# A two-layer transformer on eight cores: layer normalisation moved to GpSimd, one weight stream moved to SyncE's queue, and the scan's projections issued one chunk ahead

## Chip, cores and metric

The kernel runs on all 8 cores of one Trainium2 chip. Each core computes one batch element of 2048 tokens with its own copy of every weight, and no core talks to another. The metric is the device time of the slowest core in microseconds (us).

## What is computed

```python
def _layernorm(x, eps=1e-5):
    return (x - mean(x)) / sqrt(var(x) + eps)
x = L0_attn_x                                   # (8, 2048, 1024), one batch element a core
# layer 0
xn = _layernorm(x)
x = x + causal_softmax_attention(xn, Wq, Wk, Wv) + moe8_top2_swiglu(xn, W1, W2, W3)   # DFF 4096, 8 experts
# layer 1
xn = _layernorm(x)
#   L1_attn: xnorm = layernorm(xn)*g + b; q,k,v = xnorm @ W_qkv; gate = sigmoid(xn @ W_gate) / mean
#            q = relu(q*gate)**2 + eps, k likewise; causal linear attention (a running sum of k v^T
#            and of k, 16 heads of 64), divided by q.(sum of k); then @ W_proj
x = x + L1_attn(xn) + moe8_top2_swiglu(xn, w_gate, w_up, w_down) + shared_swiglu(xn, sw_gate, sw_up, sw_down)
```

## The kernel before

The residual stream `xres` stays in SBUF as 16 tiles of 128 tokens x 1024, in f32. All other data live in one SBUF array, `arena`, that a first-fit allocator hands out in regions. The phases run one after the other: `ln_phase` of layer 0, `attn0`, `moe` with DFF 4096 (here moe0), `ln_phase` of layer 1, `gate_phase`, `moe` with 1408 columns (moe1), `swiglu`, `scan_phase`.

**Order and waits.** `Prog.emit` appends one instruction to its engine's list, so each engine (TensorE, VectorE, ScalarE, GpSimd, SyncE) runs its own instructions strictly in the order in which the Python code emits them. `Prog.dma` puts a transfer on the queue of the engine that issues it (sync, gpsimd or scalar); each queue has eight semaphores in rotation, so a transfer waits until the one eight before it on the same queue has landed. What an instruction waits for is worked out from buffers: the last writer of what it reads, and all readers and the writer of what it overwrites. A group of matmuls (`mm_group`) signals only with its last one. `build` (L117) writes the waits as instructions of their own (L125), one for each pair of semaphore and count that this engine has not passed yet, sorted by the semaphore's name and then by count. A region that the allocator hands out again carries the counts of everything that ever read it, so the first transfer into a region that was used in moe0 has more than a thousand waits ahead of it, and each is an instruction on the issuing engine's queue.

**ln_phase (L422).** For each of the 16 tiles: VectorE takes the statistics (two `bn_stats`, `bn_aggr`, a copy of the mean), ScalarE takes the square root, VectorE the reciprocal (L458) and then the normalised tile (L462 in layer 0, L468 in layer 1). In layer 1 VectorE goes on to a second normalisation with gain and bias (L473 to L494, `gb` is loaded from `consts` on SyncE's queue) and a cast (L501). Then `trans_batch` has TensorE transpose eight 128x128 blocks and VectorE copy them to `xnT` (L347). VectorE's copy of tile t stands before the statistics of tile t+1 in its list. On GpSimd's list, in layer 0, the loads of `Wk` and `Wv` (8 + 8 slabs) stand ahead of everything in `ln_phase`; in layer 1 the load of `Wgate` follows it.

**moe0 (L731).** For each of 8 experts the tokens are taken in two halves (`ch` 0 and 1). In `ch` 0 the weights `W1` and `W2` come from HBM in f32 and are cast to bf16 by GpSimd's transfers, and SyncE writes the bf16 tiles back to HBM (`w1bf`, `w2bf`); in `ch` 1 they are read back, `w1bf` on GpSimd's queue (L787), `w2bf` on ScalarE's (L789). The tiles sit in a ring of four pairs (`wbuf`). `W3` is handled alike (L850 to L859) in a ring of eight.

**scan_phase (L967).** 16 chunks of 128 tokens. The parts of a chunk `ch`, in the order in which the code emits them:

- two groups of 24 + 3 matmuls 128x512 (L1030, L1035) for q, k and v, into three banks; VectorE's gating and squaring after the first group (L1043 to L1054) and after the second (L1059 to L1067); ScalarE copies v (L1071);
- `prefetch_chunk(ch+1)`: two loads on SyncE's queue, eight transposes and VectorE's copy to `xncT`;
- transposes of q and of k into one bank, each with VectorE's copy (L347);
- 32 VectorE copies of the running sums to `kvblk` and `ksblk` (L1084, L1089);
- 16 matmuls 128x128 for the scores, in rounds of three over the three banks (L1098), each followed by VectorE's multiplication with the mask (L1107), so a round waits for the multiplications of the round before;
- scores times v plus q times the running sums (L1114 to L1131); VectorE's division (L1139 to L1146, 16 heads one by one);
- k times v for the running sums (L1154, L1161) and their addition (L1169, L1174);
- transposes of the output, the projection (16 + 2 matmuls 128x512, L1182, L1187) and the addition to `xres` (L1193).

Chunks alternate between two sets of buffers and banks (`gi`).

Of the kernel before, what the change touches and what calls it, by code (L numbers as in the profile page):

```python
# [421 lines left out]
def ln_phase(c, layer):  # L422
    p, ar, T, TT = c.p, c.ar, c.T, c.TT
# [15 lines left out]
    for t in range(TT):  # L439
# [10 lines left out]
        m = scr.f32(0, 128, 1553, 1554)  # L450
        r = scr.f32(0, 128, 1554, 1555)
# [7 lines left out]
               reads=[Bscr], writes=[Bscr])  # L459
        xn = scr.bf(0, 128, 0, 1024)  # L460
        if layer == 0:
            p.emit("vector", lambda v, t=t, xn=xn, m=m, r=r: v.tensor_scalar(  # L462
                out=xn, in0=c.xres(t), scalar1=m, scalar2=r,
                op0=ALU.subtract, op1=ALU.mult),
                   reads=[c.Bx[t], Bscr], writes=[Bscr])
        else:
            xf = scr.f32(0, 128, 512, 1536)
            p.emit("vector", lambda v, t=t, xf=xf, m=m, r=r: v.tensor_scalar(  # L468
                out=xf, in0=c.xres(t), scalar1=m, scalar2=r,
                op0=ALU.subtract, op1=ALU.mult),  # L470
                   reads=[c.Bx[t], Bscr], writes=[Bscr])
            for hb in range(2):
                p.emit("vector", lambda v, bn6=bn6, xf=xf, hb=hb: v.bn_stats(  # L473
                    bn6[:, 6 * hb:6 * (hb + 1)], xf[:, 512 * hb:512 * (hb + 1)]),
                       reads=[Bscr], writes=[Bscr])
            p.emit("vector", lambda v, bn6=bn6, mv=mv: v.bn_aggr(mv, bn6),
                   reads=[Bscr], writes=[Bscr])
            sd2 = scr.f32(0, 128, 1551, 1552)
            r2 = scr.f32(0, 128, 1552, 1553)
            p.emit("scalar", lambda s, sd2=sd2, mv=mv: s.activation(  # L480
                sd2, mv[:, 1:2], AF.Sqrt, bias=np.float32(EPS), scale=1.0),
                   reads=[Bscr], writes=[Bscr])
            p.emit("vector", lambda v, r2=r2, sd2=sd2: v.reciprocal(r2, sd2),
                   reads=[Bscr], writes=[Bscr])
            xm = scr.f32(0, 128, 1560, 2584)
            p.emit("vector", lambda v, xm=xm, xf=xf, mv=mv, r2=r2: v.tensor_scalar(
                out=xm, in0=xf, scalar1=mv[:, 0:1], scalar2=r2,
                op0=ALU.subtract, op1=ALU.mult),
                   reads=[Bscr], writes=[Bscr])
            p.emit("vector", lambda v, xm=xm, gb=gb: v.tensor_mul(  # L490
                xm, xm, gb.f32(0, 128, 0, 1024)),
                   reads=[Bscr, gb.buf], writes=[Bscr])
            gi = t % 2
            p.emit("vector", lambda v, xm=xm, gb=gb, gi=gi: v.tensor_add(  # L494
                xnrm.bf(0, 128, 1024 * gi, 1024 * (gi + 1)), xm,
                gb.f32(0, 128, 1024, 2048)),
                   reads=[Bscr, gb.buf], writes=[xnrmb[gi]])
            p.dma("sync", c.xnorm_hbm[128 * t:128 * (t + 1), :],
                  xnrm.bf(0, 128, 1024 * gi, 1024 * (gi + 1)),
                  reads=[xnrmb[gi]], writes=[c.Bxn[t]])  # L500
            p.emit("vector", lambda v, xn=xn, xf=xf: v.tensor_copy(xn, xf),  # L501
                   reads=[Bscr], writes=[Bscr])
# [228 lines left out]
def moe(c, xnT, dff, wg, wu, wd, router_w, sigma_scale, bias, name):  # L731
    p, ar, T, TT = c.p, c.ar, c.T, c.TT
# [23 lines left out]
    for e in range(NE):  # L756
# [4 lines left out]
        for ch in range(nch):  # L761
            t0 = CH * ch
            for j in range(nj):
# [12 lines left out]
                if nch > 1 and dff == DFF0:  # L776
# [7 lines left out]
                        p.dma("sync", c.w2bf[e * nj + j], wb2.bf(0, 128, 0, 1024),  # L784
                              reads=[wb2.buf], writes=[c.Bw2bf[e * nj + j]])
                    else:
                        p.dma("gpsimd", wb1.bf(0, 128, 0, 1024), c.w1bf[e * nj + j],  # L787
                              reads=[c.Bw1bf[e * nj + j]], writes=[wb1.buf], war=[wb1.buf])
                        p.dma("scalar", wb2.bf(0, 128, 0, 1024), c.w2bf[e * nj + j],  # L789
                              reads=[c.Bw2bf[e * nj + j]], writes=[wb2.buf], war=[wb2.buf])  # L790
# [176 lines left out]
def scan_phase(c):  # L967
# [43 lines left out]
                         xncb[gi]) for d in range(DT)], 6 + gi,  # L1011
                    xncT.bf(0, 128, 1024 * gi, 1024 * (gi + 1)), xncTb[gi])

    if min(TT, nch_lim) > 0:
        prefetch_chunk(0)
    for ch in range(min(TT, nch_lim)):
        gi = ch % 2
        B0 = 3 * gi
        TB = 6 + gi
        q2, k2, vv = q2A[gi], k2A[gi], vvA[gi]  # L1020
        q2T, k2T, at, outc, outT, dsc = (q2TA[gi], k2TA[gi], atA[gi], outcA[gi],
                                         outTA[gi], dscA[gi])
        gap = gtc.bf(0, 128, 1024 * gi, 1024 * (gi + 1))
        gbuf = gtcb[gi]
        for half in range(2):
# [31 lines left out]
            else:  # L1057
# [12 lines left out]
                for s3 in range(2):  # L1070
# [1 line left out]
                        vv.bf(0, 128, 512 * s3, 512 * (s3 + 1)),  # L1072
                        c.P[B0 + 1 + s3][:, 0:512], AF.Copy, bias=0.0, scale=1.0),
                           reads=[c.BP[B0 + 1 + s3]], writes=[vv.buf])
        if ch + 1 < min(TT, nch_lim):
            prefetch_chunk(ch + 1)
        trans_batch(c, [(q2.bf(0, 128, 128 * d, 128 * (d + 1)), q2.buf)
                        for d in range(DT)], TB, q2T.bf(0, 128, 0, 1024), q2T.buf)
        trans_batch(c, [(k2.bf(0, 128, 128 * d, 128 * (d + 1)), k2.buf)
                        for d in range(DT)], TB, k2T.bf(0, 128, 0, 1024), k2T.buf)  # L1080
        for hp in range(NH // 2):
            for odd in range(2):
                hh = 2 * hp + odd
# [9 lines left out]
        for rnd in range(6):  # L1093
# [12 lines left out]
            for i, hh in enumerate(heads):  # L1106
                p.emit("vector", lambda v, hh=hh, i=i, B0=B0, at=at: v.tensor_mul(  # L1107
                    at.bf(0, 128, 128 * hh, 128 * (hh + 1)),
                    c.P[B0 + i][:, 0:128],
                    c.maskA.bf(0, 128, 0, 128)),  # L1110
                       reads=[c.BP[B0 + i], c.maskA.buf], writes=[at.buf])
        for half in range(2):
            bank = B0 + half
            mms = [(lambda t, hh=8 * half + i, i=i, bank=bank, at=at, vv=vv: t.matmul(  # L1114
# [265 lines left out]
```

How the kernel before makes its waits and increments, by code:

```python
        def run(e_obj, eng):  # L120
            k = known[eng]
            for waits, fn, inc in self.recs[eng]:
                for (s, cnt) in waits:
                    if k.get(s, -1) < cnt:
                        e_obj.wait_ge(self.sems[s], cnt)
                        k[s] = cnt
                ins = fn(e_obj)
                if inc is not None:
                    s, amt = inc
                    ins.then_inc(self.sems[s], amt)
```

## Time and profile before

| | |
|---|---|
| median of 3 runs | 11109.81 us (10406.79 to 11320.89) |
| the profiled execution | 10401.44 us; span of its slowest core 10399.9 us |
| spans of the eight cores | 10336.1 to 10399.9 us |
| TensorE busy | 8741.4 us (84%), VectorE 2286.0 us (22%), ScalarE 1141.0 us (11%), GpSimd 853.5 us (8%) |
| chain of work that ended last | PE 76%, DMA 9%, DVE 8%, issue 5%, ACT 1% |

In the views PE is TensorE, DVE VectorE, ACT ScalarE, POOL GpSimd and SP SyncE. A "start us, us" row gives the start and the length of a run of like instructions from the start of the span, then the engine, the line, the operation, its shape, the count, and in brackets how long the engine stood idle before it and what ended that. PEclk is the clock granted to TensorE as a share of 2.4 GHz.

### The profile page before, as it was taken

How to read it: one execution, taken by the hardware profiler on the slowest of the kernel's cores; microseconds unless marked ns; L12 is line 12 of the kernel's file. 1: busy time of each engine (PE TensorE's matmuls, PEld its weight loads, DVE VectorE, ACT ScalarE, POOL GpSimd, SP SyncE). 2: the span in 40 equal slices, each digit the busy share in tenths (PEclk: the TensorE clock that was granted, in tenths of full speed). 3: DMA queues.
4: the chain of work that ended last, by engine and by line, in shares of the span. 5: the costliest groups of instructions: out<-in, count | busy, mean ns of one | idle time of the engine just before them, and what ended most of it. 6: DMA issues, size and time to landing. Idle time of an engine off the chain costs nothing.

```text
span 10399.9 us, 132327 instructions; the slowest of 8 cores (10336.1 to 10399.9 us)
## 1 busy us (share of the span) xinstructions
PE 8741.4 (84%) x40939; PEld 3986.9 (38%) x41720; DVE 2286.0 (22%) x4339; ACT 1141.0 (11%) x1859; POOL 853.5 (8%) x1615
## 2 busy tenths in 40 slices
PE   5689999999999999999999990388888888996555
PEld 3444444444444444444444440133333333442222
DVE  2221121112111111111111115311111111222444
ACT  1220111111111111111111110100100000110000
POOL 0011010010010100100101100011111001000000
PEclk9899999999999999999999995699999999997666
DMA  2066374582663744836737530133333333233001
GB/s 57 1 113 143 103 158 117 130 172 79 151 152 97 156 127 120 174 86 143 161 95 149 139 97 23 35 51 55 56 55 52 50 50 55 45 78 88 11 9 39
DMA packets 499376, 954.89 MB, mean 92 GB/s; under 512 B 59776, under 2 KB 59792, under 8 KB 498576
## 3 DMA queue, kind: packets, MB, share of 16 engines
q0 software_dynamic: 213440, 418.02, 25.5%
q10 hardware_dynamic: 156960, 285.81, 9.6%
q1 hardware_dynamic: 128304, 242.55, 6.5%
q8 instruction: 368, 6.03, 0.2%
q14 instruction: 304, 2.49, 0.1%
HBM read 1073.08 MB, written 223.87 MB: 125 GB/s over the span
## 4 chain that ended last, share of the span: by engine, by line
PE 76%; DMA 9%; DVE 8%; issue 5%; ACT 1%; DVEq 0%; POOL 0%; POOLq 0%; SPq 0%; ACTq 0%
PE P L801 44%; PE P L875 20%; DMA arena<-w_down 3%; PE P L1255 3%; DMA arena<-W 3%; PE P L1030 2%; DMA w3bf<-arena 1%; PE P L1294 1%; DVE xres L902 1%; PE P L337 1%; PE P L1182 1%; PE P L625 1%; DVE arena L1146 1%; DVE arena L1107 1%; PE P L566 1%
## 5 line engine op out<-in xcount | busy, mean ns | idle before, releaser
L801 PE MATMUL P<-arena 128*128 128x512 bf16 x21567 | 4765.5, 381 | 390.2 <-DMA arena<-w_gate 319.8
L801 PEld LDWEIGHTS P<-arena 128*128 128x128 bf16 x22016 | 2160.0, 98 | 2992.3 <-issue 421.6
L875 PE MATMUL P<-arena 128*128 128x512 bf16 x10792 | 2488.9, 386 | 181.4 <-DVE xres L902 64.2
L875 PEld LDWEIGHTS P<-arena 128*128 128x128 bf16 x11008 | 1080.3, 99 | 1588.9 <-issue 391.4
L822 DVE SCALAR_TENSOR_TENSOR arena<-P,arena 128x512 bf16<-128x512 f32 x1024 | 768.5, 750 | 2769.8 <-PE P L801 2720.7
L817 ACT ACTIVATE arena<-P,arena 128x512 f32<-128x512 f32 x1024 | 704.3, 688 | 4776.3 <-PE P L801 2809.3
L902 DVE SCALAR_TENSOR_TENSOR xres<-P,arena,xres 128x512 f32<-128x512 f32 x512 | 366.5, 747 | 2482.8 <-PE P L889 1881.3
L114 POOL DMA_DIRECT2D arena<-W x768 | 406.6, 533 | 1856.8 <-PE P L801 1262.9
L834 DVE TENSOR_TENSOR arena<-arena,P 128x512 bf16<-128x512 f32 x352 | 241.9, 687 | 1235.6 <-PE P L801 1221.1
L337 PE MATMUL P<-arena 128*128 128x128 bf16 x904 | 99.6, 280 | 434.7 <-DVE arena L501 233.5
L830 ACT ACTIVATE arena<-P 128x512 f32<-128x512 f32 x352 | 210.2, 597 | 1977.8 <-PE P L801 1334.5
L1255 PE MATMUL P<-arena 128*128 128x512 bf16 x1379 | 305.4, 381 | 6.8 <-DMA arena<-sw_gate 5.1
L114 POOL DMA_DIRECT2D arena<-w1bf x256 | 137.6, 540 | 1997.0 <-PE P L801 1985.7
L1030 PE MATMUL P<-arena 128*128 128x512 bf16 x752 | 204.5, 430 | 99.5 <-DVE arena L1054 76.6
L337 PEld LDWEIGHTS P<-arena 128*128 128x128 bf16 x904 | 75.9, 125 | 456.2 <-issue 456.0
L1255 PEld LDWEIGHTS P<-arena 128*128 128x128 bf16 x1408 | 138.4, 98 | 173.7 <-issue 9.4
L1294 PE MATMUL P<-arena 128*128 128x512 bf16 x690 | 164.8, 391 | 30.6 <-DMA arena<-swdbf 11.0
L114 POOL DMA_DIRECT2D arena<-w_gate x176 | 94.3, 536 | 933.4 <-PE P L801 860.9
L1030 PEld LDWEIGHTS P<-arena 128*128 128x128 bf16 x768 | 79.8, 108 | 222.8 <-issue 160.1
L1098 PE MATMUL P<-arena 64*128 64x128 bf16 x256 | 62.6, 261 | 113.9 <-DVE arena L1107 73.5
L930 PE MATMUL P<-arena 128*128 128x512 bf16 x250 | 63.8, 404 | 98.3 <-DMA arena<-Wgate 75.5
L566 PE MATMUL P<-arena 128*128 128x128 bf16 x1024 | 88.7, 257 | 55.8 <-ACT arena L572 36.7
(135 smaller groups left out, 2377.4 us busy)
## 6 DMA issues: line engine op xcount, KB each, us to landing
arena<-W POOLq DMA_DIRECT2D x768, 256.0 KB, 5.7
arena<-w3bf ACTq DMA_DIRECT2D x768, 256.0 KB, 2.7
w1bf<-arena SPq DMA_DIRECT2D x256, 256.0 KB, 4.3
w2bf<-arena SPq DMA_DIRECT2D x256, 256.0 KB, 4.2
w3bf<-arena SPq DMA_DIRECT2D x256, 256.0 KB, 8.2
arena<-w1bf POOLq DMA_DIRECT2D x256, 256.0 KB, 3.0
arena<-w2bf ACTq DMA_DIRECT2D x256, 256.0 KB, 2.7
arena<-w_gate POOLq DMA_DIRECT2D x176, 256.0 KB, 3.8
```

Source lines behind the costliest of these rows:

```text
L114: self.emit(eng, lambda e: e.dma_start(dst, src), reads=reads, writes=writes, war=war, sem=s, amt=16, extra_waits=waits)
L337: lambda t, dst=dst, src=src: t.transpose(dst, src, c.ident.bf(0, 128, 0, 128)),
L801: [(lambda t, d=d, t0=t0, si=si, wb=wb, bank=bank: t.matmul(c.P[bank][:, 0:sub], wb.bf(0, 128, 128 * d, 128 * (d + 1)), xnT.bf(0, 128, T * ...
L817: s.activation(hscr.f32(0, 128, 0, sub), c.P[b1k][:, 0:sub], AF.Silu, bias=b1ap, scale=1.0),
L822: v.scalar_tensor_tensor(out=h.bf(0, 128, CH * j + sub * si, CH * j + sub * (si + 1)), in0=c.P[b2k][:, 0:sub], scalar=b2ap, in1=hscr.f32(0 ...
L830: p.emit("scalar", lambda s, b1k=b1k: s.activation(hscr.f32(0, 128, 0, sub), c.P[b1k][:, 0:sub], AF.Silu, bias=0.0, scale=1.0), reads=[c.B ...
L834: p.emit("vector", lambda v, j=j, si=si, b2k=b2k: v.tensor_mul(h.bf(0, 128, CH * j + sub * si, CH * j + sub * (si + 1)), hscr.f32(0, 128, ...
L875: pt0=pt0, t0=t0, last_k=last_k: t.matmul(c.P[bank][:, 0:512], h.bf(0, 128, CH * k + (pt0 - t0) + 128 * tt4, CH * k + (pt0 - t0) + 128 * ( ...
L902: cwap=cwap: v.scalar_tensor_tensor(out=c.xres(tglob)[:, 512 * hf:512 * (hf + 1)], in0=c.P[bank][:, 0:512], scalar=cwap, in1=c.xres(tglob) ...
L1030: mms.append((lambda t, d=d, col=col, s3=s3, gi=gi, B0=B0: t.matmul(c.P[B0 + s3][:, 0:512], xncT.bf(0, 128, 1024 * gi + 128 * d, 1024 * gi ...
L1255: [(lambda t, d=d, g0=g0, g1=g1, wb=wb, bank=bank: t.matmul(c.P[bank][:, 0:g1 - g0], wb.bf(0, 128, 128 * d, 128 * (d + 1)), xnT.bf(0, 128, ...
L1294: bank=bank, pt0=pt0: t.matmul(c.P[bank][:, 0:512], hreg.bf(0, 128, T * k + pt0 + 128 * tt4, T * k + pt0 + 128 * (tt4 + 1)), w3b.bf(0, 128 ...
```

## The change

Three edits, made together. The normalisation of a tile in both `ln_phase`s is issued on GpSimd in place of VectorE. The read of `w1bf` in moe0's second half of tokens goes to SyncE's queue in place of GpSimd's. In `scan_phase` the projections of a chunk, with its gating and the transposes of q and k, become a function `qkv_part`; the one for chunk `ch+1` is emitted between the scores of chunk `ch` and the rest of `ch`, and `prefetch_chunk(ch+1)` goes to the head of the loop body.

```diff
@@ ln_phase
         if layer == 0:
-            p.emit("vector", lambda v, t=t, xn=xn, m=m, r=r: v.tensor_scalar(
+            p.emit("gpsimd", lambda g, t=t, xn=xn, m=m, r=r: g.tensor_scalar(
                 out=xn, in0=c.xres(t), scalar1=m, scalar2=r,
                 op0=ALU.subtract, op1=ALU.mult),
                    reads=[c.Bx[t], Bscr], writes=[Bscr])
         else:
             xf = scr.f32(0, 128, 512, 1536)
-            p.emit("vector", lambda v, t=t, xf=xf, m=m, r=r: v.tensor_scalar(
+            p.emit("gpsimd", lambda g, t=t, xf=xf, m=m, r=r: g.tensor_scalar(
                 out=xf, in0=c.xres(t), scalar1=m, scalar2=r,
                 op0=ALU.subtract, op1=ALU.mult),
                    reads=[c.Bx[t], Bscr], writes=[Bscr])
@@ moe
                     else:
-                        p.dma("gpsimd", wb1.bf(0, 128, 0, 1024), c.w1bf[e * nj + j],
+                        p.dma("sync", wb1.bf(0, 128, 0, 1024), c.w1bf[e * nj + j],
                               reads=[c.Bw1bf[e * nj + j]], writes=[wb1.buf], war=[wb1.buf])
@@ scan_phase
-    if min(TT, nch_lim) > 0:
-        prefetch_chunk(0)
-    for ch in range(min(TT, nch_lim)):
+    def qkv_part(ch):
...
-        if ch + 1 < min(TT, nch_lim):
-            prefetch_chunk(ch + 1)
         trans_batch(c, [(q2.bf(0, 128, 128 * d, 128 * (d + 1)), q2.buf)
                         for d in range(DT)], TB, q2T.bf(0, 128, 0, 1024), q2T.buf)
         trans_batch(c, [(k2.bf(0, 128, 128 * d, 128 * (d + 1)), k2.buf)
                         for d in range(DT)], TB, k2T.bf(0, 128, 0, 1024), k2T.buf)
+
+    nch = min(TT, nch_lim)
+    if nch > 0:
+        prefetch_chunk(0)
+        qkv_part(0)
+    for ch in range(nch):
...
+        if ch + 1 < nch:
+            prefetch_chunk(ch + 1)
         for hp in range(NH // 2):
             for odd in range(2):
...
                        reads=[c.BP[B0 + i], c.maskA.buf], writes=[at.buf])
+        if ch + 1 < nch:
+            qkv_part(ch + 1)
         for half in range(2):
             bank = B0 + half
```

## Rows read from the trace of the kernel before

**Rows 1.** Windows: busy us (instructions) of PE, PEld, DVE, ACT, POOL; PEclk, DMA, GB/s.

```profile
0.00:94.30 94.30, 16.22 (x129) 12.63 (x131) 53.29 (x115) 4.52 (x17) 9.85 (x24) 1.00 0.59 134
...
520.00:6228.00 5708.00, 5487.51 (x24732) 2460.26 (x25231) 974.65 (x1340) 723.03 (x1062) 548.09 (x1032) 0.98 0.56 130
...
9478.00:10400.00 922.00, 496.64 (x3169) 251.33 (x3200) 413.22 (x1335) 19.11 (x32) 10.96 (x21) 0.65 0.10 27
```

**Rows 2.** Waits of PE, 520 to 6200 us: total us, times, longest.

```profile
PE P L875 <- DMA arena<-W: 54.0, 89, 2.6
PE P L801 <- DMA arena<-W: 44.1, 8, 7.0
```

**Rows 3.** Timeline of POOL, 0 to 190 us: first and last Wv load.

```profile
13.31 0.53 POOL L114 DMA_DIRECT2D arena<-Wv  x1 [6.83 <-DMA arena<-Wk]
...
36.37 0.53 POOL L114 DMA_DIRECT2D arena<-Wv  x1 [2.69 <-DMA arena<-Wk]
```

**Rows 4.** Timeline of DVE, 0 to 160 us: normalisation of tiles 0 and 15.

```profile
10.89 0.81 DVE L462 TENSOR_SCALAR arena<-xres,arena 128x1024 bf16<-128x1024 f32 x1
...
92.07 0.81 DVE L462 TENSOR_SCALAR arena<-xres,arena 128x1024 bf16<-128x1024 f32 x1
```

**Rows 5.** Groups by line on POOL: busy us, mean ns of one, idle before.

```profile
L980 POOL MEMSET arena<- 128x1024 bf16 x1 | 1.0, 970 | 0.0
...
L366 POOL IOTA arena<- 128x128 f32 x1 | 0.2, 229 | 0.0
```

**Rows 6.** Line 125, the wait instructions of GpSimd's queue: durations, first and last start.

```profile
L125 POOLq EVENT_SEMAPHORE  x7508: 17/17/17, 12.8 to 9512.9; - x198
```

**Rows 7.** Timelines of DVE, PE and POOL, 6229 to 6620 us.

```profile
6283.53 1.23 DVE L490 TENSOR_TENSOR arena<-arena 128x1024 f32<-128x1024 f32 x1 [46.02 <-DMA arena<-consts]
...
6472.24 1.01 PE L337 MATMUL P<-arena 128*128 128x128 bf16 x8 [11.67 <-DVE arena L501]
6545.69 0.63 PE L930 MATMUL P<-arena 128*128 128x512 bf16 x1 [72.44 <-DMA arena<-Wgate]
...
6541.64 4.25 POOL L114 DMA_DIRECT2D arena<-Wgate  x8 [469.21 <-issue]
```

**Rows 8.** Timeline of PE over one chunk of the scan, 9847 to 9903 us.

```profile
9847.72 5.35 PE L1030 MATMUL P<-arena 128*128 128x512 bf16 x24
...
9858.56 2.29 PE L1030 MATMUL P<-arena 128*128 128x512 bf16 x5 [4.74 <-DVE arena L1054]
9861.08 4.67 PE L1030 MATMUL P<-arena 128*128 128x512 bf16 x18 [0.22 <-issue]
9865.67 0.82 PE L1035 MATMUL P<-arena 1*128 1x512 bf16 x3
...
9870.83 1.01 PE L337 MATMUL P<-arena 128*128 128x128 bf16 x8 [3.34 <-DVE arena L347]
...
9877.62 5.01 PE L1098 MATMUL P<-arena 64*128 64x128 bf16 x13 [4.32 <-DVE arena L1107]
9883.56 0.58 PE L1114 MATMUL P<-arena 128*128 128x64 bf16 x8 [0.93 <-DVE arena L1107]
...
9896.85 4.89 PE L1182 MATMUL P<-arena 128*128 128x512 bf16 x15 [1.32 <-DVE arena L347]
...
9902.21 1.04 PE L1030 MATMUL P<-arena 128*128 128x512 bf16 x4
```

**Rows 9.** Timeline of DVE over the same chunk.

```profile
9847.90 1.48 DVE L1193 TENSOR_TENSOR xres<-xres,P 128x512 f32<-128x512 f32 x2 [5.93 <-PE P L1187]
...
9869.40 1.28 DVE L347 COPY arena<-P 128x1024 bf16<-128x1024 bf16 x2
9871.95 0.69 DVE L347 COPY arena<-P 128x1024 bf16<-128x1024 bf16 x1 [1.27 <-PE P L337]
9872.55 0.18 DVE L1084 CAST arena<-arena 64x64 bf16<-64x64 f32 x1
...
9877.18 6.23 DVE L1107 TENSOR_TENSOR arena<-P,arena 128x128 bf16<-128x128 f32 x16
```

More of the change, by code:

```diff
@@ L1020, in scan_phase @@
         q2, k2, vv = q2A[gi], k2A[gi], vvA[gi]
-        q2T, k2T, at, outc, outT, dsc = (q2TA[gi], k2TA[gi], atA[gi], outcA[gi],
-                                         outTA[gi], dscA[gi])
+        q2T, k2T = q2TA[gi], k2TA[gi]
         gap = gtc.bf(0, 128, 1024 * gi, 1024 * (gi + 1))
@@ L1080, in scan_phase @@
                         for d in range(DT)], TB, k2T.bf(0, 128, 0, 1024), k2T.buf)
+    nch = min(TT, nch_lim)
[3 more added lines that the diff above has]
+    for ch in range(nch):
+        gi = ch % 2
+        B0 = 3 * gi
+        TB = 6 + gi
+        q2, k2, vv = q2A[gi], k2A[gi], vvA[gi]
+        q2T, k2T, at, outc, outT, dsc = (q2TA[gi], k2TA[gi], atA[gi], outcA[gi],
+                                         outTA[gi], dscA[gi])
+        if ch + 1 < nch:
+            prefetch_chunk(ch + 1)
         for hp in range(NH // 2):
```

## The prediction

> **What bounds the kernel now.** Read first the page's slices and the table of windows. In moe0, 5708 us long, TensorE is busy 5487.51 us at a granted clock of 0.98 [rows 1]: that stretch is bound by matmuls, and only its small waits can move. The first layer normalisation (94.30 us, TensorE busy 16.22 us) and the scan (922 us, TensorE busy 496.64 us, clock 0.65, VectorE busy 413.22 us) are bound by neither engine [rows 1]. There one sees chains: each engine waits for the other. All three edits must therefore be priced as links in a chain, from the timelines, and moe0's waits from the view of waits.
>
> **Normalisation on GpSimd, layer 0.** Edit one removes a 0.81 us VectorE instruction from each tile and puts a GpSimd one in its place. Nothing overlaps it: VectorE's next work on the tile is the copy of its transposes, and the next tile's statistics stand behind that copy in VectorE's list. Two costs follow.
>
> The first is GpSimd's queue. The sixteen loads of Wk and Wv stand ahead; each Wv load waits for a Wk slab to land, and the last issues at 36.37 us and ends at 36.90 [rows 3]. Tile 0 was normalised at 10.89 [rows 4]; it now starts at about 37.0. TensorE has all sixteen transposes ahead of its first projection, so the whole 26.1 us lie on the path: +26.1.
>
> The second is GpSimd's duration P. No row of this kernel shows an arithmetic instruction on GpSimd. Nearest is a memset of the same 128x1024 shape, 970 ns, which only writes: the lower end. The upper end takes the iota, 229 ns for 128 columns, times eight: 1.83 us [rows 5]. I take 1.2 us, nearer the memset because it has the same size. The hand-overs between engines I count as equal on both sides. Each tile gains 1.2 - 0.81 = 0.39 us on its 5.41 us period ((92.07 - 10.89)/15, [rows 4]): 16 x 0.39 = +6.2 us (bounds +2.6 and +16.3).
>
> The Trainium skill, GPSIMD Engine Reference, section 4.1 (Engine selection), calls elementwise work on GpSimd about twice as slow as on VectorE with two inputs, and roughly at line rate with one. Against the 0.81 us row [rows 4], twice would make P 1.62 us and the sum 13 us higher than with my 1.2; line rate would put it near the lower end.
>
> **Layer 1.** Tile 0 is covered: VectorE stands 46.02 us for the gain and bias [rows 7], which come late because SyncE first runs 1031 waits for VectorE counts of moe0 (counted in the lists that `build` writes) after moe0 has ended. The new reads of w1bf on SyncE make it pass TensorE's counts earlier, not VectorE's, so this wait stays. The other fifteen tiles pay 15 x 0.39 = +5.9 us (+2.4 to +15.3).
>
> Then Wgate. Its first load issues at 6541.64, 68.4 us after the last transpose ended (6472.24 + 1.01), and TensorE stands 72.44 us for it [rows 7]. GpSimd's queue runs wait instructions in that time [rows 6]; the list has 1024 ScalarE counts, 100 TensorE counts, 1058 VectorE counts and 19 of transfers. Sorted so, GpSimd passed the first 1024 while idle, stopped at the last TensorE count, and ran 1077 after the normalisation: 68.4/1077 = 63.5 ns each. After the change GpSimd executes sixteen normalisations first, and each waits for VectorE's latest count. So the VectorE part is passed already, all but three; but the ScalarE part can only begin behind the last normalisation, and so can TensorE's part, which grows from 100 to 226, because GpSimd no longer waits for buffers of w1bf in moe0. That is 1024 + 226 + 22 = 1272 waits, 80.8 us, beginning some 9 us before the phase's end (from the normalisation to the end of the transposes): 72 us stay exposed against 68.4. I take +4, with 0 and +8 as bounds. One long list goes and another comes in its place.
>
> **w1bf on SyncE's queue.** 256 loads move. On GpSimd what stood behind them is the next expert's bias row, which waits for the last matmul of the expert before and holds W1 behind it either way: TensorE's eight waits at L801, 44.1 us, stay. The W3 waits, 54.0 us, fall in the first half of tokens, in which no w1bf is read [rows 2]. TensorE's list of waits in this stretch has no row for w1bf. On SyncE the loads stand behind the last w3bf write and ahead of the next expert's write-backs; a load waits for the ring of four pairs, as before, and the write-backs can't start before that expert's W1 lands. I price the edit at 0. What hides it is the ring: four tiles of 32 matmuls at 223 ns each (5.35/24, [rows 8]), some 28 us, between a load and its use.
>
> **The scan.** A chunk takes 54.5 us (9847.72 to 9902.21, [rows 8]). The new order hands TensorE the projections of ch+1 only after the sixteen score matmuls of ch. Those are paced by VectorE, three banks at a time, and VectorE takes them up only after the 32 copies. So TensorE still idles through the copies (9872.55 to 9877.18) and the masks (6.23 us, [rows 9]), and the rest of ch stands behind the projections. Link by link:
>
> - the addition to xres, 1.48 us, ran under the next projections [rows 9]. Now VectorE has it ahead of the copies, with nothing running on TensorE but transposes: +1.6 with its hand-over;
> - the first projection group came straight behind the output projection at 223 ns a matmul (5.35/24) and took 6.10 us (to 9858.56 - 4.74). The second, after 4.74 us idle, began at 458 ns (2.29/5), half speed, and took 7.93 [rows 8]. The first group now also follows a near-idle stretch: +1.83;
> - the scores no longer make TensorE wait for the last masks: -0.93 [rows 8];
> - the copy of the transposed k now runs under the next matmuls (9871.84 to 9872.55, [rows 8, 9]): -0.71;
> - the xncT copy (half of 1.28 us, [rows 9]) moves along the path: 0.
>
> Net +1.8 us, over fifteen chunks +27. Bounds: the first group at full speed throughout, 0; all 27 of its matmuls at 458 ns, 12.4 us in place of 7.93, +94.
>
> **Sum.** 26.1 + 6.2 + 5.9 + 4 + 0 + 27 = +69 us on the profiled execution's 10401.4: 10471 us, 0.7% longer. The low bounds add to 26.1 + 2.6 + 2.4 = +31 (10432), the high ones to 26.1 + 16.3 + 15.3 + 8 + 94 = +160 (10561). The three runs shown have their median at 11109.81, 6.8% above; the profiled execution lies at their lower end (10406.79), and the forecast is for executions of that kind.
>
> **Rivals.**
>
> *The scan does overlap.* Its idle time speaks for it: 922 - 497 us of TensorE. If both projection groups (16 us) hid behind copies, masks and the division, fifteen chunks would return 14 us each net: 10401 + 42 - 214 = 10229. Faster than 2% (under 10193) needs a chunk below 37.8 us. Against it stands TensorE's order: nothing of ch+1 is ahead of the scores. The Trainium skill, Perfetto Trace Analysis, section Optimization Strategy, says that interleaving regimes with different busiest engines may improve the time; this rival is that rule at work.
>
> *moe0 gains.* If GpSimd's freed queue brought W1 and W3 in time, the 98 us of rows 2 would go: 10373. Against it: the bias row, and that W3 is late in the other half of tokens.
>
> *GpSimd's normalisation is dear.* Without P the sum is +57; slower than 2% (+208) needs 31 x (P - 0.81) = 151, so P = 5.7 us, six times the memset. At P = 3: 10526.
>
> *w1bf late on SyncE (slower).* Each of 256 loads would block TensorE. From 0.54 us a load on, the other terms with it, the kernel is 2% slower; at 1 us: 10727. The 28 us of the ring speak against it.
>
> *The clock stays low in the scan.* Both projection groups at 458 ns throughout add 134 us to the forecast: 10605; the first alone, 67: 10538.
>
> **Chances.** Forecast, with its own bounds 10432 to 10561: 0.70. Clock low 0.08, dear normalisation 0.07 (0.03 of it beyond 2%), moe0 gains 0.05, overlap 0.05 (0.03 beyond 2%), w1bf late 0.05 (all beyond 2%). About 2% is what a measurement of this kernel can tell from no change. So: faster 0.03, same 0.89, slower 0.08. The range runs from 10400, with room below the low bounds, to 10590, which takes in the dear normalisation at P = 3 and half of the clock rival, and leaves out moe0's gain, the overlap and late loads.
>
> **What would show it.** Right: the first GpSimd normalisation near 37 us and TensorE's first projection near 126; P between 0.97 and 1.83; TensorE's wait for Wgate still about 70 us; moe0's length unchanged within 10 us; a scan chunk of 56.3 us, its first projection group nearer 7.9 than 6.1 us. Wrong: a chunk below 50 us, a w1bf row among TensorE's waits, or a normalisation that starts before the last Wv load.

## The result and the profile after

The changed kernel's undisturbed runs took 10602.70, 10607.23 and 10620.55 us, those of the kernel before 10398.50 and 10406.79. The ratio, of the first two against these two, is 1.0194, 95% interval 1.0151 to 1.0238: the kernel is slower, and whether by a little less or a little more than 2% stays undecided. All three times lie above the forecast range's upper end of 10590. In some executions one die of the chip (four cores), or both, ran at a lower clock; runs and dies without that are called undisturbed, and the stage times and spans below are theirs.

The page of the changed kernel, its first lines and two slices: the busy shares hardly moved, which is why stages, not shares, have to be read.

```profile
span 10605.6 us, 130385 instructions; the slowest of 8 cores (10510.2 to 10605.6 us)
...
PE 8851.9 (83%) x41720; PEld 3998.1 (38%) x41720; DVE 2261.4 (21%) x4307; ACT 1143.1 (11%) x1859; POOL 835.4 (8%) x1391
...
PE   4689999999999999999999980388888888996555
...
PEclk9889999999999999999999985699999999997776
```

The stages, as means over the cores (us), cut at marks in TensorE's timeline: LN0 ends with the first K projection; moe0 (with attention) with its last bias matmul; the gap with the first transposes of layer 1's normalisation, LN1 with the last of them; the Wgate wait with L930's first matmul; the middle (gate, moe1, swiglu) with the scan's first projection.

| kernel | LN0 | attention, moe0 | gap | LN1 | Wgate wait | middle | scan | span |
|---|---|---|---|---|---|---|---|---|
| before | 92.9 | 6114.5 | 63.5 | 186.3 | 72.2 | 2925.2 | 913.3 | 10367.9 |
| after | 172.6 | 6124.7 | 63.4 | 231.8 | 73.1 | 2942.0 | 963.9 | 10571.6 |
| difference | +79.7 | +10.2 | -0.1 | +45.5 | +0.9 | +16.8 | +50.6 | +203.7 |
| forecast | +32.3 | 0 | 0 | +5.9 | +4 | 0 | +27 | +69 |

**LN0.** GpSimd's timeline after, 0 to 150 us. The last Wv load stands where it did [rows 3]; the first normalisation follows it at 36.79, against 10.89 on VectorE [rows 4]. Each takes 3.78 us in place of 0.81, and they start 8.71 us apart (from 45.39 to 54.10), where the period was 5.41: 3.30 us more a tile, of which 2.97 are the instruction and 0.33 the hand-overs to GpSimd and back.

```profile
36.22 0.53 POOL L114 DMA_DIRECT2D arena<-Wv  x1 [3.02 <-DMA arena<-Wk]
36.79 3.78 POOL L462 TENSOR_SCALAR arena<-xres,arena 128x1024 bf16<-128x1024 f32 x1
45.39 3.78 POOL L462 TENSOR_SCALAR arena<-xres,arena 128x1024 bf16<-128x1024 f32 x1 [4.83 <-DVE arena L458]
54.10 3.78 POOL L462 TENSOR_SCALAR arena<-xres,arena 128x1024 bf16<-128x1024 f32 x1 [4.93 <-DVE arena L458]
```

Groups by line and shape on GpSimd, after (busy us, mean ns of one, idle before): the output type, bf16 in layer 0 and f32 in layer 1, makes no difference.

```profile
L462 POOL TENSOR_SCALAR arena<-xres,arena 128x1024 bf16<-128x1024 f32 x16 | 60.5, 3779 | 74.0 <-DVE arena L458 74.0
L468 POOL TENSOR_SCALAR arena<-xres,arena 128x1024 f32<-128x1024 f32 x16 | 60.5, 3778 | 647.3 <-DVE arena L458 647.3
```

**LN1 and Wgate.** Timelines of DVE, POOL and PE, 6340 to 6720 us. The gain and bias still hold VectorE for 42.76 us, so tile 0 is covered and the gap stays at 63.4. The normalisations then come 15.35 us apart (6583.50 to 6598.85), where layer 1's period was 12.31 before. Wgate's first load issues 80.76 us after the last normalisation began.

```profile
6375.39 1.23 DVE L490 TENSOR_TENSOR arena<-arena 128x1024 f32<-128x1024 f32 x1 [42.76 <-DMA arena<-consts]
...
6583.50 3.78 POOL L468 TENSOR_SCALAR arena<-xres,arena 128x1024 f32<-128x1024 f32 x1 [11.57 <-DVE arena L458]
6598.85 3.78 POOL L468 TENSOR_SCALAR arena<-xres,arena 128x1024 f32<-128x1024 f32 x1 [11.57 <-DVE arena L458]
6679.61 4.30 POOL L114 DMA_DIRECT2D arena<-Wgate  x8 [76.98 <-issue]
6683.99 1.01 PE L930 MATMUL P<-arena 128*128 128x512 bf16 x2 [73.28 <-DMA arena<-Wgate]
```

PE's timeline before, the transposes of two neighbouring tiles of layer 1, for the period:

```profile
6311.59 1.01 PE L337 MATMUL P<-arena 128*128 128x128 bf16 x8 [11.30 <-DVE arena L501]
6323.90 1.01 PE L337 MATMUL P<-arena 128*128 128x128 bf16 x8 [11.30 <-DVE arena L501]
```

**The scan.** PE's timeline over one chunk after, from score round to score round: 10278.79 - 10220.82 = 57.97 us, where a chunk took 54.5 [rows 8]. The scores' 6.40 us wait covers the addition to xres and the 32 copies; then both projection groups run at 8.2/24 = 342 ns a matmul.

```profile
10220.82 0.28 PE L1107 MATMUL P<-arena 64*128 64x128 bf16 x3
10227.50 5.01 PE L1107 MATMUL P<-arena 64*128 64x128 bf16 x13 [6.40 <-DVE arena L1116]
10232.45 8.23 PE L1027 MATMUL P<-arena 128*128 128x512 bf16 x24
10240.61 0.81 PE L1032 MATMUL P<-arena 1*128 1x512 bf16 x3
10246.16 8.19 PE L1027 MATMUL P<-arena 128*128 128x512 bf16 x24 [4.73 <-DVE arena L1051]
...
10278.79 0.28 PE L1107 MATMUL P<-arena 64*128 64x128 bf16 x3
```

DVE over the same chunk: the addition to xres now stands ahead of the copies and the masks.

```profile
10220.45 1.48 DVE L1204 TENSOR_TENSOR xres<-xres,P 128x512 f32<-128x512 f32 x2 [5.96 <-PE P L1198]
10221.84 0.68 DVE L347 COPY arena<-P 128x1024 bf16<-128x1024 bf16 x1
10222.44 0.17 DVE L1093 CAST arena<-arena 64x64 bf16<-64x64 f32 x1
...
10227.07 6.23 DVE L1116 TENSOR_TENSOR arena<-P,arena 128x128 bf16<-128x128 f32 x16
```

Windows over the same chunk after (columns as in [rows 1]): the score stretch, then the first and the second projection group, at a granted clock of 0.67 and 0.68, between the two levels (1.00 is 2.4 GHz, 0.50 is 1.2 GHz).

```profile
10221.00:10232.40 11.40, 3.38 (x16) 1.31 (x13) 9.33 (x49) 0.00 (x0) 0.00 (x0) 0.66 0.00 1
10232.45:10241.40 8.95, 8.95 (x28) 3.18 (x27) 0.64 (x3) 0.00 (x0) 0.00 (x0) 0.67 0.00 0
...
10246.16:10255.10 8.94, 8.94 (x29) 3.18 (x30) 0.00 (x0) 0.00 (x0) 0.00 (x0) 0.68 0.01 2
```

The same two groups in the kernel before, first then second. The first one, straight behind the output projection, had the full clock.

```profile
9847.72:9853.10 5.38, 5.38 (x26) 2.36 (x26) 1.38 (x2) 0.00 (x0) 0.00 (x0) 1.00 0.00 0
9858.56:9866.40 7.84, 7.62 (x26) 2.85 (x27) 0.00 (x0) 0.00 (x0) 0.00 (x0) 0.76 0.00 1
```

### The profile page after: what moved, and what is told of

It reads as the page before. It is cut to its first block, busy times and chain, and to the rows that moved or that the text cites. A ratio compares the mean times of both kernels' runs of the same rounds, so it can differ in the third digit from the quotient of the medians.

```text
span 10605.6 us, 130385 instructions; the slowest of 8 cores (10510.2 to 10605.6 us)
## 1 busy us (share of the span) xinstructions
PE 8851.9 (83%) x41720; PEld 3998.1 (38%) x41720; DVE 2261.4 (21%) x4307; ACT 1143.1 (11%) x1859; POOL 835.4 (8%) x1391
## 4 chain that ended last, share of the span: by engine, by line
PE 76%; DMA 9%; DVE 7%; issue 5%; POOL 1%; ACT 1%; DVEq 0%; POOLq 0%; SPq 0%; ACTq 0%
PE P L801 44%; PE P L875 19%; DMA arena<-w_down 3%; PE P L1266 3%; DMA arena<-W 3%; PE P L1027 2%; DMA w3bf<-arena 1%; PE P L1305 1%; DVE xres L902 1%; PE P L1193 1%; PE P L337 1%; PE P L625 1%; DVE arena L1157 1%; PE P L566 1%; POOL arena L462 1%
## 5 line engine op out<-in xcount | busy, mean ns | idle before, releaser
L801 PE MATMUL P<-arena 128*128 128x512 bf16 x22016 | 4798.7, 381 | 389.4 <-DMA arena<-w_gate 345.5
L801 PEld LDWEIGHTS P<-arena 128*128 128x128 bf16 x22016 | 2161.2, 98 | 3023.1 <-issue 455.8
L875 PE MATMUL P<-arena 128*128 128x512 bf16 x11008 | 2500.7, 385 | 173.9 <-DVE xres L902 60.2
L875 PEld LDWEIGHTS P<-arena 128*128 128x128 bf16 x11008 | 1079.1, 99 | 1594.4 <-issue 395.4
L1027 PE MATMUL P<-arena 128*128 128x512 bf16 x768 | 261.9, 518 | 95.8 <-DVE arena L1051 77.0
L1266 PE MATMUL P<-arena 128*128 128x512 bf16 x1408 | 306.6, 381 | 5.7 <-DMA arena<-sw_gate 5.7
L1305 PE MATMUL P<-arena 128*128 128x512 bf16 x704 | 166.5, 392 | 28.8 <-DMA arena<-swdbf 10.7
L930 PE MATMUL P<-arena 128*128 128x512 bf16 x256 | 62.6, 396 | 99.5 <-DMA arena<-Wgate 75.4
```

Of the source, the lines that this page charges most:

```text
L801: [(lambda t, d=d, t0=t0, si=si, wb=wb, bank=bank: t.matmul(c.P[bank][:, 0:sub], wb.bf(0, 128, 128 * d, 128 * (d + 1)), xnT.bf(0, 128, T * ...
L875: pt0=pt0, t0=t0, last_k=last_k: t.matmul(c.P[bank][:, 0:512], h.bf(0, 128, CH * k + (pt0 - t0) + 128 * tt4, CH * k + (pt0 - t0) + 128 * ( ...
L1027: mms.append((lambda t, d=d, col=col, s3=s3, gi=gi, B0=B0: t.matmul(c.P[B0 + s3][:, 0:512], xncT.bf(0, 128, 1024 * gi + 128 * d, 1024 * gi ...
L1266: [(lambda t, d=d, g0=g0, g1=g1, wb=wb, bank=bank: t.matmul(c.P[bank][:, 0:g1 - g0], wb.bf(0, 128, 128 * d, 128 * (d + 1)), xnT.bf(0, 128, ...
L1305: bank=bank, pt0=pt0: t.matmul(c.P[bank][:, 0:512], hreg.bf(0, 128, T * k + pt0 + 128 * tt4, T * k + pt0 + 128 * (tt4 + 1)), w3b.bf(0, 128 ...
```

## The experiments

### Each edit alone

The normalisations alone on GpSimd:

```diff
-            p.emit("vector", lambda v, t=t, xn=xn, m=m, r=r: v.tensor_scalar(
+            p.emit("gpsimd", lambda g, t=t, xn=xn, m=m, r=r: g.tensor_scalar(
...
-            p.emit("vector", lambda v, t=t, xf=xf, m=m, r=r: v.tensor_scalar(
+            p.emit("gpsimd", lambda g, t=t, xf=xf, m=m, r=r: g.tensor_scalar(
```

> Only the normalisations on GpSimd, the rest as before. Theory 'parts add up': the trace of the changed kernel shows 3.78 us a tile, so layer 0's phase ends near 172 us (94 before), layer 1's sixteen tiles take 232 us (186 before); the wait for Wgate falls from 73 to about 65 us, because GpSimd still reads w1bf and so has 126 TensorE counts (8 us at 63.5 ns) fewer left to pass. Together +117 us, 1.1% longer. Rival 'the parts interact': GpSimd, which still issues the w1bf loads here, is slowed by them, and the time is nearer the full change's +1.9%.

Ratio 1.0105, interval 1.0067 to 1.0142. On the four undisturbed cores LN0 is 172.1 and LN1 231.8, as after; the scan 913.2 and the middle 2923.1, as before. The Wgate wait is 64.7, 7.5 less than before. The mean span is 10484.7 against 10364.5 of the same cores before, +120, near the +117 of 'parts add up'. More than half of the loss is here.

The reads of w1bf alone on SyncE's queue:

```diff
-                        p.dma("gpsimd", wb1.bf(0, 128, 0, 1024), c.w1bf[e * nj + j],
+                        p.dma("sync", wb1.bf(0, 128, 0, 1024), c.w1bf[e * nj + j],
```

> Only w1bf's reads on SyncE's queue. Theory 'hidden by the ring': no stretch changes, layer 0's attention with moe0 stays within the 30 us by which the cores of one execution differ, time within 0.2%. Rival 'the remainder is w1bf': what the layer norms (78 + 46 us) and the scan (46 to 55 us) leave of the 200 us, some 20 to 30 us, is this edit: 0.25% longer, with longer waits of TensorE for W or w1bf in moe0.

One undisturbed run at 10423.93 against 10395.28 to 10435.15 of the kernel before beside it; mean span 10375.9 against 10367.9. No stage but moe0 moved by more than 4 us (6127.3, +12.8), and of moe0 more is said below. By itself it is worth nothing, or close to it.

The scan's new order alone (the diff's third part):

> Only the new order in the scan. Theory 'in-order queues': the chunk takes 57.9 us as in the changed kernel (54.5 before), the scan 46 to 55 us longer, 0.5% in all; both projection groups take about 9 us. Rival 'the scan is disturbed by the other edits': with those undone the chunk is at 56.3 us, as first worked out, or below 54.5 us.

The scan takes 963.4 us and everything else is as before; one undisturbed run, 10446.73. Mean span +49 (10413.4 against 10364.5). So the scan's +50 is its own, and it is nearly twice what the sum held.

### What an operation costs on GpSimd

Scratch instructions on GpSimd for the first three tiles, the normalisation itself left on VectorE:

```diff
+                G(lambda g, sb=sb, xt=xt, m=m, r=r: g.tensor_scalar(
+                    out=sb[:, 0:512], in0=xt[:, 0:512], scalar1=m, scalar2=r,
+                    op0=ALU.subtract, op1=ALU.mult))
...
+                    out=sb[:, 0:128], in0=xt[:, 0:128], scalar1=m, scalar2=r,
...
+                    out=sb, in0=xt, scalar1=m, scalar2=None, op0=ALU.subtract))
...
+                    out=sb, in0=xt, scalar1=0.5, scalar2=2.0,
...
+                G(lambda g, sb=sb, xt=xt: g.tensor_copy(sb, xt))
+                G(lambda g, sf=sf, xt=xt: g.tensor_add(sf, xt, xt))
```

> The kernel before with extra GpSimd instructions into unused scratch in the first three tiles of layer 0 (work added, nothing left out): the same normalisation on 512 and on 128 columns, one operation instead of two, two operations with constants instead of two per-token scalars, a plain copy, and an addition of two tensors. Theory 'per element': time grows with the columns, about 1.9 us for 512 and 0.5 us for 128, and the two per-token scalars make it dear: with constants or one operation it falls well below 3.78 us. Rival 'fixed cost': some 2.5 us per instruction whatever its size, so 128 columns also take over 2 us. Rival 'any read from SBUF is dear': the copy takes over 3 us too, against 0.97 us of a memset that only writes.

GpSimd's timeline, in the order of the diff:

```profile
35.50 2.08 POOL L472 TENSOR_SCALAR arena<-xres,arena 128x512 bf16<-128x512 f32 x1
37.75 0.79 POOL L475 TENSOR_SCALAR arena<-xres,arena 128x128 bf16<-128x128 f32 x1 [0.17 <-POOL arena L472]
38.72 2.84 POOL L478 TENSOR_SCALAR arena<-xres,arena 128x1024 bf16<-128x1024 f32 x1 [0.17 <-POOL arena L475]
41.72 3.63 POOL L480 TENSOR_SCALAR arena<-xres 128x1024 bf16<-128x1024 f32 x1 [0.16 <-POOL arena L478]
45.50 1.04 POOL L483 CAST arena<-xres 128x1024 bf16<-128x1024 f32 x1
46.68 1.89 POOL L484 TENSOR_TENSOR arena<-xres 128x1024 f32<-128x1024 f32 x1
```

Reading f32 and writing bf16 is not the cost: the copy takes 1.04 us, about the memset's 970 ns [rows 5]. Nor is a fixed part: from 128 to 512 to 1024 columns (0.79, 2.08, 3.78) it is some 3.3 ns a column and 0.4 us besides. Nor are the per-token operands: constants save 0.15 us, so this half of the theory 'per element' was wrong. What is left is tensor_scalar itself, 2.84 us for one operation and 3.78 for two, where an addition of two tensors takes 1.89. Why it is dearer than that addition, no run here shows.

### The queue ahead of tile 0

The changed kernel, with Wv's loads emitted behind `ln_phase` in GpSimd's list:

```diff
-            wv = stream_wslabs(c, c.Wv, DT, 1024, "wv")
+            wv = stream_wslabs(c, c.Wv, DT, 1024, "wv", late=(wv_late := []))
             xnT = ln_phase(c, layer=0)
+            for go in wv_late:
+                go()
...
```

> The changed kernel, with Wv's eight loads issued on GpSimd's queue behind the first layer normalisation instead of ahead of it. Theory 'the queue held tile 0': the first GpSimd normalisation starts near 9.3 us in place of 36.8, and the phase ends 27 us earlier, near 145 us; nothing else changes. Rival 'the data held it': x or Wk lands late, the first normalisation starts after 20 us whatever is queued, and the phase ends near 160 us or later.

GpSimd's timeline, first normalisations: tile 0 at 9.39 in place of 36.79.

```profile
4.85 1.63 POOL L114 DMA_DIRECT2D arena<-Wk  x3
9.39 3.78 POOL L468 TENSOR_SCALAR arena<-xres,arena 128x1024 bf16<-128x1024 f32 x1 [2.91 <-DVE arena L464]
17.99 3.78 POOL L468 TENSOR_SCALAR arena<-xres,arena 128x1024 bf16<-128x1024 f32 x1 [4.83 <-DVE arena L464]
```

LN0 falls from 172.6 to 145.6: the queue was worth 27.0 us, the rest of LN0's loss, 52.7 us, is the instruction with its hand-overs. One undisturbed run, 10567.40. The mean span fell by 39.0: moe0 took 6115.4 here, 9.3 less than in the changed kernel.

### Is the slow projection in the scan the clock?

The scan's new order alone (`c_scan`), plus matmuls of no use into the free transpose bank between the score rounds, so that TensorE works while VectorE copies and masks: 14 after the first round and 3 (`f_fill`) or 1 (`f2_fill1`) after each later one. They are work added, and that is to be remembered in the times.

```diff
+            nf = 14 if rnd == 0 else 3
+            mm_group(c, [TB], [(... c.P[TB][:, 0:512], q2T.bf(0, 128, 0, 128), wqkv.bf(0, 128, 0, 512) ...)
+                for f in range(nf)])
```

> The scan's new order alone (as in the run with only that edit) plus work that is added: 14 matmuls 128x512 behind the first round of scores and 3 behind each later round, into a bank nobody reads, so that TensorE isn't idle before the projections. Theory 'the clock': the first projection group falls from 9.0 to about 6.1 us, the second from 9.0 to 7.9 or less, the chunk from 57.9 to about 54 us and the scan by some 55 us, at a granted clock well above 0.70. Rival 'the order itself': the groups are long because they wait, and stay at 9 us; the scan stays near 963 us or grows by the added matmuls.

> As the run with added matmuls in the scan, but with one instead of three behind the later rounds of scores (14 behind the first stay). Theory 'the clock': the first projection group stays near 6.1 us while the rounds of scores get about 2 to 3 us shorter than with three, so that the chunk falls to 55 to 56 us, 2 us under the new order without filling. Rival: one matmul a round is too little to keep the clock, the group is back at 8 to 9 us and the chunk at 58 us or more.

Windows of `f_fill` over one chunk: score stretch, first group, second group.

```profile
10062.50:10077.40 14.90, 10.63 (x42) 3.47 (x43) 9.95 (x51) 0.00 (x0) 0.00 (x0) 0.77 0.01 2
10077.41:10083.40 5.99, 5.99 (x28) 2.45 (x26) 0.00 (x0) 0.00 (x0) 0.00 (x0) 1.00 0.00 0
10088.20:10096.70 8.50, 8.24 (x26) 3.09 (x27) 0.00 (x0) 0.00 (x0) 0.00 (x0) 0.70 0.00 0
```

With TensorE busy 10.63 us of the score stretch, in place of 3.38, the first group is back at 1.00 and at 6.1 us: the 2.87 us that it had lost are the clock. But the chunk is no shorter (10120.32 - 10062.24 = 58.08), because the added matmuls lengthen the stretch from 11.6 to 15.2 us. With one per round (windows of `f2_fill1` below: score stretch, first group) the first group got a clock of 0.82 and 7.4 us, and the scan took 964.2 us: no gain either. There the 16 projection matmuls of the output took 6.5 us in place of 5.2, so part of what the two groups gained was lost again. My hope that a lighter filling would pay was wrong.

```profile
10129.70:10142.30 12.60, 8.08 (x36) 3.01 (x33) 9.85 (x51) 0.00 (x0) 0.00 (x0) 0.83 0.01 2
10142.30:10149.60 7.30, 7.30 (x28) 2.81 (x26) 0.13 (x1) 0.00 (x0) 0.00 (x0) 0.82 0.00 0
```

The second group takes 8.5 us in `f_fill` and 8.1 in `f2_fill1`, between the 7.93 of the kernel before and the 8.9 of `c_scan`. In `f_fill` it is slower than before although the first group ahead of it ran at 1.00 in both; why is not shown.

### Where the rest of the loss lies

The changed kernel with w1bf back on GpSimd's queue; the other two edits stay.

```diff
-                        p.dma("sync", wb1.bf(0, 128, 0, 1024), c.w1bf[e * nj + j],
+                        p.dma("gpsimd", wb1.bf(0, 128, 0, 1024), c.w1bf[e * nj + j],
```

> The changed kernel with the reads of w1bf back on GpSimd's queue; the other two edits stay. It asks where the rest of the changed kernel's loss lies, the part that neither the normalisations nor the scan hold: +10 us in attention and moe0, +17 us between Wgate's wait and the scan, mean over the cores. Theory A (the move of w1bf costs in company with the other edits): moe0 back near 6115 us, the middle near 2925 us, TensorE's wait for moe1's w_gate back from 330 to some 306 us a core, and with LN0 +80, LN1 +46 and scan +51 a mean span of some 10545 us. Theory B (these waits move with how the cores run against each other, whatever the edit): the middle stays near 2940 us and the w_gate wait near 325 us. A third outcome, Wgate's wait, is sure in either: GpSimd then waits for buffers of w1bf in moe0 again, so its wait before the gate should be about 65 us, as with the normalisation edit alone, and not 73.

On the four undisturbed cores (0 to 3; the changed kernel's same four in brackets): moe0 6111.3 (6119.8), Wgate wait 64.8 (73.2), middle 2914.9 (2939.1), mean span 10518.3 (10561.0). TensorE's wait for moe1's `w_gate` fell from 328 to 303 us, which is the middle's 24 us. It is the longest wait of all, in the slowest core of the kernel before:

```profile
PE P L801 <- DMA arena<-w_gate: 319.8, 9, 38.2
```

and in that of the changed kernel:

```profile
PE P L801 <- DMA arena<-w_gate: 345.5, 9, 40.9
PE P L337 <- DVE arena L501: 279.3, 16, 63.6
PE P L337 <- POOL arena L462: 156.4, 16, 40.8
...
PE P L875 <- DMA arena<-W: 60.1, 81, 2.3
...
PE P L801 <- DMA arena<-W: 42.7, 8, 6.6
```

That speaks for w1bf's move in company with the other edits, theory A. Spans say the same. `k_noW1` is 162 us above the kernel before that ran beside it (10518.3 against 10356.7, the same four cores), and the normalisations and the scan alone gave 120 + 49 = 169: without the move these two add up, and nothing is left over. Twelve undisturbed dies of the changed kernel have mean spans of 10555 to 10594 us. And the middle, 2925.2 us before, is 2921.3 with the move alone, 2923.1 with the normalisations alone, and 2941.2 in `d_wvlate`, which has both.

Against it: `k_noW1` is one execution. With the move alone (`b_w1`) the mean of that wait is 304 us, as before (306). In `g_maxwait` below, where w1bf stays on GpSimd's queue, it is 323 and the middle 2939.8. Single cores of the kernel before already differ by 32 us in that wait (290 to 322). And moe0's 10 us do not go with the move: `d_wvlate` has it too, and moe0 there is as short as before (6115.4). So the place of the last 27 us is known, the weight loads at the start of moe1's experts and some in moe0, and the runs point at w1bf's move beside the normalisations for the 17 in the middle. By what way it works there, where no w1bf is read, stays open.

### A version that is faster

Three ideas from the readings, on the kernel before. Waits written once for each semaphore, with the highest count only:

```diff
             for waits, fn, inc in self.recs[eng]:
+                most = {}
+                for (s, cnt) in waits:
+                    most[s] = max(cnt, most.get(s, -1))
+                waits = sorted(most.items())
```

> The kernel before, with only the highest count kept of the waits that an instruction has on one semaphore (the lower ones follow from it). Theory 'the wait instructions are the stall': VectorE's 46 us for gain and bias falls below 10, TensorE's 72 us for Wgate below 15, together 95 to 110 us, 1% of the time; layer 0, moe0 and the scan stay. Rival 'the loads are the stall': the two waits stay within 10 us of 46 and 72.

PE's timeline at the end of moe0: 17.01 us after the last bias matmul the transposes of LN1 start.

```profile
6292.09 1.90 PE L893 MATMUL P<-arena 1*128 1x512 bf16 x8
6310.99 1.01 PE L341 MATMUL P<-arena 128*128 128x128 bf16 x8 [17.01 <-DVE arena L505]
```

The gap falls from 63.5 to 17.0 and the Wgate wait from 72.2 to 7.2: -111.5 us that were only wait instructions. In this execution moe0 (+20), the middle (+15) and the scan (+10, on two cores above all) gave part of it back: mean span -69, one undisturbed run, 10362.58 against 10389.12 to 10395.67. Five undisturbed dies of its other executions gave back less: mean spans of 10263 to 10277 us, where four of the kernel before beside them had 10353 to 10373, so about -92.

The 32 copies of the running sums emitted ahead of the output projection in place of ahead of the scores, in the old order and in the new:

```diff
-        for hp in range(NH // 2):
-            for odd in range(2):
...
                         for d in range(DT)], TB, outT.bf(0, 128, 0, 1024), outT.buf)
+        for hp in range(NH // 2):
+            for odd in range(2):
...
```

> The kernel before, with the 32 copies of the running sums moved ahead of the addition to xres of the chunk before, so that they run while TensorE does the output projection. Theory 'the idle time was VectorE's, under the projection': each chunk loses the 4.6 us of the copies, 54.5 to about 50 us, the scan 914 to about 845 us. Rival: VectorE takes them up late and the next projections' gating is pushed back, so the chunk keeps 52 us or more.

> The scan's new order alone with the 32 copies moved under the projection, as in the run that moved them in the old order. Theory 'in-order queues': the new order keeps its handicap: the chunk falls by the 4.6 us of the copies from 57.9 to about 53.3 us, still some 3 us above the old order with the same move (49.9). Rival 'the copies were what spoiled the new order': without them in the way the projections overlap the masks, and the chunk falls below 49 us.

In `h_kvearly` the scan took 857 us on cores 2 to 5, at a granted clock of 0.66 (0.65 before), 56 less; a chunk took 51.1 us where about 50 was expected, and TensorE's wait between the first two score rounds, 4.32 us before [rows 8], was 0.3. In `h2_kvearly_skew` the scan took 879.0 us, 84 less than `c_scan`, and a chunk 53.2, as 'in-order queues' had it (53.3): the copies, now beside the projection matmuls, have left the path, and the new order stays the longer one.

All of it together on the old order, with two further edits: the transposes of tile t emitted behind the normalisation of tile t+1 in `ln_phase`, and two rows for the bias in place of one.

```diff
-        trans_batch(c, [(xn[:, 128 * d:128 * (d + 1)], Bscr) for d in range(DT)],
+        if held is not None:
+            held()
+        held = (lambda xn=xn, Bscr=Bscr, t=t: trans_batch(...))
...
-        b3row = ar.alloc(1024, name + "_b3")
+        b3rows = [ar.alloc(1024, f"{name}_b3{i}") for i in range(2)]
```

> The kernel before with four other edits: only the highest of an instruction's waits on one semaphore; the 32 copies of the running sums ahead of the addition to xres (under the projection); the transposes of tile t in both layer norms issued behind the normalisation of tile t+1; two bias rows in turn in moe0. Theory 'chains': gap before layer 1's first transposes 63 to about 20 us and Wgate 72 to 7 (-109), scan chunk 54.5 to 49.9 (-70), layer norms 92 to about 65 and 186 to about 165 (-48), moe0 37 us less, because W1 of the next expert no longer waits for the last bias matmul: together some -260 us, 2.5% faster than before. Rival 'given back': the time returns in moe0 and in moe1, which are bound by memory and by matmuls, and the gain is under 1.5%.

PE's timeline over a chunk of `w_best`: 9981.12 - 9929.91 = 51.2 us, the first group at full speed, and 0.29 us where the scores waited 4.32.

```profile
9929.91 5.35 PE L1041 MATMUL P<-arena 128*128 128x512 bf16 x24
...
9955.24 0.51 PE L1097 MATMUL P<-arena 64*128 64x128 bf16 x3 [0.94 <-DVE arena L351]
9956.04 2.25 PE L1097 MATMUL P<-arena 64*128 64x128 bf16 x6 [0.29 <-DVE arena L1106]
...
9981.12 5.35 PE L1041 MATMUL P<-arena 128*128 128x512 bf16 x24
```

Undisturbed runs 10188.93 and 10192.50 against 10380.04 and 10382.12 of the kernel before: 0.982, two runs each and so without an interval. It beats both kernels, by less than the 2.5% of 'chains': the scan gained 54 us in place of 70, moe0 20 in place of 37, and the middle gave 12 back. By stage against before: LN0 72.0 (-20.9), moe0 6094.1 (-20.4), gap 17.0 (-46.5), LN1 165.9 (-20.4), Wgate 7.0 (-65.2), middle 2937.7 (+12.5), scan 859.1 (-54.2). With the same copies moved, the old order's scan is 20 us shorter than the new one's (857 in `h_kvearly` and 859.1 here against 879.0).

## Why the prediction was wrong

**GpSimd's duration P: the step that failed.** The mechanism was right, nothing overlaps the instruction and every tile pays; the size was not. P was taken as 1.2 us between bounds of 0.97 and 1.83; it is 3.78. The memset and the iota were the nearest rows of the trace, but neither reads, subtracts or multiplies, and the measured copy (1.04) shows that they bound only the moving of data. LN0 lost 52.7 us to it where the sum had 6.2, LN1 45.5 where it had 5.9: 86 of the 134.5 us by which the means miss. About 5 of LN0's 52.7 are the hand-overs, 0.33 us a tile, which the prediction counted as equal on both sides. The rival "dear normalisation" had the right mechanism, priced at P = 3.

The Trainium skill, GPSIMD Engine Reference, section 4.1 (Engine selection), puts elementwise work on GpSimd at roughly line rate with one input and at about twice VectorE's time with two, from which P is estimated at 0.81 to 1.62 us [rows 4]. The runs do not agree: tensor_scalar, with one tensor as input, is 3.78/0.81 = 4.7 times VectorE's time. The addition of two tensors takes 1.89 us.

**The scan: direction right, size half.** The chunk was put at 56.3 us and is 58.0. Links as forecast: the xres addition on the path, the score wait and the k copy gone. The first group was to cost 7.93 as the second did; it costs 8.97, because it now starts behind a stretch in which TensorE was busy 3.38 of 11.40 us, and is granted 0.67 where the second group before had 0.76. `f_fill` shows that this is the clock. And the second group, which the sum left at 7.93, costs 8.94; what slows it is not isolated by any run. The two together add 2.87 + 1.01 us a chunk in place of 1.83: the price of a group is not its own, it goes with what TensorE did ahead of it. The +50.6 us were inside the bounds (0 to 94). The rival "the clock stays low", which slows both groups, was right in kind: of the 134 us that it added to the forecast, 24 came.

**The queue: right.** +26.1 forecast, 27.0 by `d_wvlate`; the first normalisation at 36.79 against "near 37". The first projection came at 172.4, not near 126, by P and the hand-overs.

**Layer 1's lists: right.** Tile 0 is covered (gap 63.4). Wgate: 1272 waits, 80.8 us, were forecast from the last normalisation, and 80.76 are measured from its start, during which the waits already run; the wait is 73.1 us, near the 72 exposed. The 63.5 ns each are right too: in the trace of the kernel before, 1078 wait instructions of GpSimd's queue start between 6473.29 and 6541.13, 63.0 ns apart, though the view gives each a duration of 17 ns [rows 6]. The w1bf edit's part of it, 226 - 100 = 126 waits of 63.5 ns or 8.0 us, shows too: without that edit the wait is 64.7 (`a_ln`) and 64.8 (`k_noW1`).

**w1bf on SyncE: right as far as the runs go.** No wait for w1bf appears among TensorE's; the waits at L801 and L875 for W are 42.7 and 60.1 us on the slowest core (44.1 and 54.0 in [rows 2]), 42.1 and 51.7 as means over the cores (39.9 and 48.6 before). That the bias row causes the first was also right: with two rows, in `w_best`, it has no row left. But 17 us more are lost in the middle and 10 in moe0, which no step held. `k_noW1` points at this edit in company with the normalisations for the 17; their way of working is open.

**Put together** on the means: 203.7 = 27.0 (queue) + 98.2 (P, both layers) + 0.9 (Wgate) + 50.6 (scan) + 27.0 (open) - 0.1 (gap). Had P alone been right in it, the forecast would have been 10471 + 31 x 2.58 = 10551. P is the largest miss, but it did not take the time out of the range by itself: the forecast with the 86 us of P and the 24 of the scan comes to 10581, just under the upper end of 10590, and it is the open 27 us that go beyond it. The upper bound for P, and with it the range, came from rows of a different kind of operation.

## What to carry to other kernels

A bound from the nearest row holds only for the same kind of operation; where an instruction goes to an engine that has never run its kind in the trace, its duration wants one measurement before it is put on a chain, and the range should leave room for several times the nearest row. Reordering in-order queues takes the cover of a group along with the group: look at what now runs just ahead of it, and at the clock it will start with. Work that can be put under a long matmul group (the 32 copies under the projection), and waits written once per semaphore, gave more than the moves between engines.

## What was not expected of the hardware

On GpSimd, tensor_scalar over 128x1024 costs 2.84 us with one operation and 3.78 us with two, more than an addition of two tensors (1.89) and far more than a copy (1.04): its price goes with the kind of operation, not with bytes. TensorE's granted clock for the same 27 matmuls was 1.00, 0.82 and 0.67, as the engine had been busy 10.63 of 14.90, 8.08 of 12.60 and 3.38 of 11.40 us before. And passed waits are not free: without the 1031 on SyncE's queue and the 1077 on GpSimd's, two waits of other engines were 111.5 us shorter, and the span 69 to 92 us.
